# A twelve-layer perceiver kernel: the probability transposes of two cross attentions are moved ahead of the values on TensorE, and the turn of the result behind the added groups

## The chip, the cores and the metric

One Trainium2 chip, one of its cores. The metric is the device time of one execution in microseconds (us). Three runs of the kernel before took 2902.0 to 2906.33 us, with a median of 2902.53 us.

## The reference

The model has four layers of cross attention, attention and feed-forward on a state `x` of 128 rows by 256. The change touches the first two cross attentions alone. In both, a few queries attend to a long context of S2 = 12544 rows:

```python
# layer 0: 16 heads of 64; x is normalised, context is ctx_1024
k, v = split(context @ w_kv); q = x @ w_q
attn = softmax(q @ k.T * scale)            # 128 x 12544 for each head
out = relu((attn @ v) @ w_out1) @ w_out2   # then normalised, times gamma
# layer 1: 8 heads of 64; keys and values from the normalised context
# and, behind it, from the normalised x itself (128 more rows); masked
sim = where(mask, (q * scale) @ k.T * scale, -max)
out = layernorm((softmax(sim) @ v) @ Wo)
```

## The kernel before, in words

The program runs stages one after the other: `stage_l0_xattn` (its tensors are `l0x_...` in the profile) is the first cross attention, `stage_l1_xattn` (`l1x_...`) the second; two short stages lie between them. Both build one `ProjectedAttention` and run its per-engine loops.

The context is cut into 14 chunks of 896 rows (`NCH`, `CH`), 7 tiles of 128 each (`CT`). Heads go in pairs, so layer 0 has `P` = 8 pairs and layer 1 has 4. One step `m` is one pair of heads on one chunk: `M` = 8 x 14 = 112 steps in the first stage, 4 x 15 = 60 in the second, whose fifteenth chunk is the 128 rows of `x` (short steps). The engines run apart and meet at semaphores. Each engine's order is written by hand in `pe`, `act`, `dve`, `pool`.

In the loop of `pe` (TensorE) a step issues, in this order:

- `pe_keys` (L438): two halves of the keys of the next step, 6 fp32r products of 128x448 each (the three products of a high and a low part);
- `pe_scores` (L473): the scores of step m for both heads `a` = 0, 1. A head has 64 rows, so the two heads use the upper and the lower 64 rows of the array side by side; 12 weight loads of 64\*128;
- `pe_values` (L518): attention times values of step m-2, 7 tiles by 4 strips of 32 columns of the array, weight loads of 128\*32;
- `pe_transposes` (L494 for the first four tiles, L504 for the last three) of the probabilities of step m-1, head 1 first, then head 0: 14 transposes of 128x128;
- `pe_turn` (L525): one transpose that turns the result of step m-2;
- `pe_group` (L458): the groups that `self.plan` gives to this step, 0 to 6 of them, 6 fp32r products of 128x512 each: they make values from the context, and in the first stage also keys and values for layer 2 (`ContextSide`, "side");
- in the first stage `pe_sum` (L1045), 28 fp32 products, once in 8 steps.

Behind TensorE, ScalarE and VectorE empty PSUM. `act_keys` (L568, 128x448) and `dve_keys` (L677) make the high and low parts of the keys. `dve_max` (L691) takes the scores with the running maximum, `act_exp` (L593) the exponential. `act_turned` (L603) copies the first four transposed tiles of a head (512 columns) to SBUF and `dve_turned` (L714) the last three (384 columns). `dve_out` (L720) copies the values' result, `pe_turn` turns it, and `dve_acc` (L730) adds it to the accumulator, scaled by `act_alpha` (L610). `act_group` (L582) and the side's `act_in` (L908) empty the groups.

PSUM has eight banks: two pairs for the scores, `ps_kv` (two banks that keys, groups, sums and the transposes of head 1 take in turn; `pe_slot` waits until the bank's last user has been read), `ps_ta` for the first four tiles of head 0, `ps_tb` for its last three. The fourth quarter of `ps_tb` is `ps_o`, where the values and the turn write. So the transposes of head 0, the values and the turn share a bank, and semaphores "ptb0", "outT", "turn" and "acc" order them.

The end of a step's chain on the other engines is known by the semaphores "pta0", "pta1", "ptb0" and "ptb1" (copies of transposed tiles done), which `pe_values` waits for.

## Time and profile before

| what | value |
|---|---|
| median of three runs | 2902.53 us (2902.0 to 2906.33) |
| the profiled execution | 2897.6 us, its span 2895.9 us |
| mean granted TensorE clock over the span | 0.942 |
| busy over the span | TensorE 2611.0 us (90%), VectorE 1712.4 (59%), ScalarE 1378.4 (48%), GpSimd 676.6 (23%) |

PE is TensorE's products, PEld its weight loads, DVE VectorE, ACT ScalarE, POOL GpSimd. Lnnn is a line of the kernel. A row of a timeline merges like instructions that follow each other: its start, its length, xcount, and in square brackets the idle time of that engine ahead of it with what ended it; "issue" means that nothing the profile shows released it. A transpose counts as a product with a weight load of its own. A weight load's shape, as 64\*128 or 128\*32, is the rows and columns of the array that it uses. The ends of products are modelled, so starts are compared below, of weight loads above all.

### The profile page before, as it was taken

To read this page: it belongs to the slowest core of one execution; us is meant where nothing else is said; L and a number is where in the kernel's file an instruction comes from. 1 tells how busy PE (TensorE), PEld (TensorE's weight loads), DVE (VectorE), ACT (ScalarE), POOL (GpSimd) and SP (SyncE) were. 2 spreads that over 40 slices of the span, in tenths; PEclk is the share of its full clock that TensorE was granted. 3 is DMA by queue.
4 is the path that set the end of the run, shared out by engine and by line. 5 is a ranking of instruction groups with operands and counts; after the bars stand their busy time and mean duration, and the time that the engine had idled before them with its cause. 6 is when DMAs were issued, how large, how long until landed. Compare 5 with 4: busy or idle time off the path is not lost. (4 is left out here: it accounts for less than half of the span.)

```text
span 2895.9 us, 68705 instructions
## 1 busy us (share of the span) xinstructions
PE 2611.0 (90%) x25956; PEld 2216.5 (77%) x25956; DVE 1712.4 (59%) x4344; ACT 1378.4 (48%) x2583; POOL 676.6 (23%) x894
## 2 busy tenths in 40 slices
PE   7999999999999999996869999999665779999973
PEld 6888888888888888875758888888454567888852
DVE  4566565665656655665855655555553457666526
ACT  4555555555555555543635655555200114555531
POOL 1323123230232302220134455542010110010100
PEclk9999999999999999997989999999877789999985
DMA  4011110111101111004620111110426543444210
GB/s 159 14 53 40 52 52 14 52 40 52 52 14 52 40 53 40 14 23 183 216 81 34 65 65 65 65 69 2 184 81 237 206 159 101 131 129 129 65 34 19
DMA packets 65112, 227.22 MB, mean 78 GB/s; under 512 B 12300, under 2 KB 22240, under 8 KB 59328
## 3 DMA queue, kind: packets, MB, share of 16 engines
q1 hardware_dynamic: 62128, 209.63, 21.2%
q0 software_dynamic: 2304, 8.39, 0.8%
q8 instruction: 211, 3.46, 0.5%
q10 hardware_dynamic: 368, 4.92, 0.4%
q14 instruction: 101, 0.83, 0.1%
HBM read 196.85 MB, written 26.05 MB: 77 GB/s over the span
## 5 line engine op out<-in xcount | busy, mean ns | idle before, releaser
L458 PE MATMUL l0x_psum<-l0x_fast 128*128 128x512 f32 x1764 | 433.4, 398 | 3.5 <-DVE l0x_fast L671 2.3
L458 PEld LDWEIGHTS l0x_psum<-l0x_fast 128*128 128x128 f32 x1764 | 324.0, 189 | 69.7 <-DVE l0x_fast L671 2.6
L593 ACT ACTIVATE l0x_sbuf<-l0x_sbuf 128x896 f32<-128x896 f32 x224 | 233.4, 1042 | 231.4 <-DVE l0x_sbuf L691 231.4
L1592 ACT ACTIVATE ahead<-l3x_psum 128x512 f32<-128x512 f32 x392 | 221.0, 597 | 200.3 <-PE l3x_psum L1533 193.6
L1660 DVE CUSTOM_DVE_ANT_0 l3x_sbuf<-l3x_psum,key_bias,l3x_sbuf 128x896 f32<-128x896 f32 x224 | 249.5, 1150 | 94.0 <-PE l3x_psum L1515 78.2
L438 PE MATMUL l0x_psum<-l0x_fast 128*128 128x448 f32 x1344 | 293.4, 368 | 4.9 <-POOL l0x_fast L790 4.8
L438 PEld LDWEIGHTS l0x_psum<-l0x_fast 128*128 128x128 f32 x1344 | 252.6, 189 | 29.8 <-issue 5.0
L691 DVE CUSTOM_DVE_ANT_0 l0x_sbuf<-l0x_psum,l0x_sbuf 128x896 f32<-128x896 f32 x224 | 249.0, 1149 | 21.6 <-PE l0x_psum L473 21.6
L823 POOL TENSOR_TENSOR l0x_sbuf<-l0x_sbuf 128x2 f32<-128x2 f32 x112 | 32.3, 289 | 897.0 <-ACT l0x_sbuf L610 897.0
L677 DVE TENSOR_TENSOR l0x_fast<-l0x_psum,l0x_fast 128x448 fp32r<-128x448 f32 x224 | 136.8, 616 | 138.5 <-ACT l0x_fast L568 138.5
L1531 PE MATMUL l3x_psum<-l3x_fast,key_bias 128*128 128x256 f32 x784 | 208.9, 296 | 0.7 <-DVE l3x_fast L1670 0.7
L568 ACT ACTIVATE l0x_fast<-l0x_psum 128x448 fp32r<-128x448 f32 x224 | 120.5, 545 | 171.9 <-PE l0x_psum L438 171.9
L1533 PE MATMUL l3x_psum<-l3x_fast,last_keys 128*128 128x256 f32 x784 | 199.6, 284 | 0.0
L518 PE MATMUL l0x_psum<-l0x_sbuf 128*32 128x128 f32 x6272 | 195.7, 274 | 1.2 <-DVE l0x_sbuf L730 1.2
L518 PEld LDWEIGHTS l0x_psum<-l0x_sbuf 128*32 128x32 f32 x6272 | 165.6, 109 | 35.2 <-issue 33.7
L677 DVE TENSOR_TENSOR l1x_fast<-l1x_psum,l1x_fast 128x448 fp32r<-128x448 f32 (+1 forms) x116 | 69.9, 612 | 204.8 <-ACT l1x_fast L568 204.6
L593 ACT ACTIVATE l1x_sbuf<-l1x_sbuf 128x896 f32<-128x896 f32 (+1 forms) x120 | 120.0, 1000 | 115.0 <-DVE l1x_sbuf L691 115.0
L582 ACT ACTIVATE l0x_sbuf<-l0x_psum 128x512 f32<-128x512 f32 x196 | 117.7, 600 | 109.0 <-PE l0x_psum L458 108.9
L473 PE MATMUL l0x_psum<-l0x_fast 64*128 64x448 f32 x1344 | 167.4, 381 | 0.0
L1531 PEld LDWEIGHTS l3x_psum<-l3x_fast,key_bias 128*128 128x128 f32 x784 | 149.0, 190 | 22.4 <-issue 16.5
L933 DVE BATCH_NORM_STATS2 l0x_sbuf<-l0x_sbuf 128x6 f32<-128x256 f32 x98 | 41.9, 428 | 206.3 <-ACT l0x_sbuf L908 206.3
L714 DVE COPY l0x_sbuf<-l0x_psum 128x384 f32<-128x384 f32 x224 | 124.9, 558 | 58.7 <-PE l0x_psum L525 40.7
(703 smaller groups left out, 5314.9 us busy)
## 6 DMA issues: line engine op xcount, KB each, us to landing
ahead<-in_L_ffn_W SPq DMA_DIRECT2D x32, 1024.0 KB, 4.8
last_keys<-ctx_high SPq DMA_DIRECT2D x98, 224.0 KB, 3.3
l0x_sbuf<-in_ctxT SPq DMA_DIRECT2D x14, 896.0 KB, 6.2
l0x_sbuf<-in_ctx_rows SPq DMA_DIRECT2D x14, 896.0 KB, 4.5
ctx_high<-l0x_fast SPq DMA_DIRECT2D x14, 896.0 KB, 7.8
ctx_low<-l0x_fast SPq DMA_DIRECT2D x14, 896.0 KB, 10.3
soon<-in_ctxT SPq DMA_DIRECT2D x14, 896.0 KB, 5.0
ahead<-in_ctx_pairs SPq DMA_DIRECT2D x56, 224.0 KB, 3.6
```

The source lines that it names most:

```text
L438: mm = pe.matmul(ps[:, 0:width], self.wk[w][:, c, pr * T:(pr + 1) * T], x[:, c, lo:lo + width], start=(j == 0), stop=(j == len(products) - 1))
L458: mm = pe.matmul(ps[:, :], x[:, c, t * T:(t + 1) * T], weights[w][:, c, :], start=(j == 0), stop=(j == len(products) - 1))
L473: mm = pe.matmul(self.ps_s[a][:, i, 0:width], self.q[q][half, pr, :], self.k[k][half, m % 2, lo:lo + width], start=(j == 0), stop=(j == 2))
L518: mm = pe.matmul(self.ps_o[32 * c:32 * c + 32, :], self.v[:, m // 4 % 2, t, at:at + 32], self.pT[:, (2 * m + c // 2) % 4, t, :], start=(t ...
L593: act.activation(self.p[:, (2 * m + a) % 4, 0:width], self.sm[:, a, 0:width], ACT.Exp, scale=-1.0, bias=self.negm[:, n % 2, 2 * pr + a:2 * ...
L677: dve.tensor_tensor(self.k[1][:, m % 2, lo:lo + width], self.ps_kv[self.slot["k", m, i]][:, 0:width], self.k[0][:, m % 2, lo:lo + width].b ...
L691: dve.tensor_tensor_reduce(self.sm[:, a, 0:parts * width].rearrange("p (i c) -> p i c", i=parts), self.ps_s[a][:, 0:parts, 0:width], bias. ...
L714: dve.tensor_copy(self.pT[:, i % 4, 4:CT, :], cols(self.turned_banks(m, a)[1], CT - 4)).then_inc(s.sem(f"ptb{a}"), 1)
L1531: pe.matmul(ps_t[b][:, h * 2 * T:(h + 1) * 2 * T], bias[:, t * T:(t + 1) * T], eye[:, :, :].rearrange("p a t -> p (a t)"), start=True, sto ...
L1533: mm = pe.matmul(ps_t[b][:, h * 2 * T:(h + 1) * 2 * T], kst[g % 2][:, t * T:(t + 1) * T], qb[:, i % 2, :, :].rearrange("p a t -> p (a t)") ...
L1592: act.activation(p[:, u % R, :, :, :].rearrange("p h a t -> p (h a t)"), ps_t[slot["tiles", u]][:, :], ACT.Exp).then_inc(s.sem("p"), 1)
L1660: dve.tensor_tensor_reduce(junk[:, a, :].rearrange("p (i c) -> p i c", i=2), ps_s[a][:, :, 0:HALF], bias[:, n * CH:(n + 1) * CH].bitcast(F ...
```

## The change

On TensorE the transposes of step m-1 come directly behind the scores, head 0 first and then head 1, the values of step m-2 behind them, and the turn behind the groups. The last three tiles of head 0 are now copied by ScalarE (`act_turned_end`, ahead of the exponentials) and the first four by VectorE (`dve_turned`, between the two maxima); head 1 stays as it was, its last three tiles under the name `dve_turned_end`. The accumulation on VectorE goes to the beginning of the next step. The values wait, in addition, for ScalarE's copy of head 0's last three tiles of the step behind, since both use `ps_tb`.

```diff
@@ -496,7 +496,7 @@
         if self.tiles(n) > 4:
             if a == 0:
                 self.wait(pe, "ptb0", m)
-                self.wait(pe, "outT", m)
+                self.wait(pe, "outT", m - 1)
                 self.wait(pe, "acc", 2 * (m - 2) + 2)
             else:
                 self.pe_slot(pe, "tb", m, 1)
@@ -512,6 +512,7 @@
             pe.wait_ge(s.sem(f"ptb{a}"), self.tb_count(m + 1))
         pe.wait_ge(s.sem("v"), self.ready[m // 4])
         self.wait(pe, "acc", 2 * (m - 1) + 2)
+        pe.wait_ge(s.sem("ptb0"), self.tb_count(m + 2))
         for t in range(self.tiles(n)):
             for c in range(4):
                 at = pr % 4 * T + 32 * c
@@ -534,17 +535,17 @@
                 self.pe_keys(pe, m + 1, i)
             if m < self.M:
                 self.pe_scores(pe, m)
+            if 0 < m <= self.M:
+                self.pe_transposes(pe, m - 1, 0)
+                self.pe_transposes(pe, m - 1, 1)
             if m >= 2:
                 self.pe_values(pe, m - 2)
-            if 0 < m <= self.M:
-                self.pe_transposes(pe, m - 1, 1)
-                self.pe_transposes(pe, m - 1, 0)
-            if m >= 2:
-                self.pe_turn(pe, m - 2)
             if m == 0:
                 pe.wait_ge(s.sem("w_low"), 2 if self.side is None else 3)
             for use in self.plan.get(m, []):
                 self.pe_group(pe, use)
+            if m >= 2:
+                self.pe_turn(pe, m - 2)
             if self.side is not None and self.closes(m):
                 self.side.pe_sum(pe, m // self.P, self.pe_slot(pe, "sum", m // self.P, 0))
 
@@ -597,11 +598,18 @@
     def act_turned(self, act, m, a):
         s = self.s
         i, n = 2 * m + a, m // self.P
-        tiles = min(4, self.tiles(n))
         act.wait_ge(s.sem(f"ta_ps{a}"), m + 1)
         self.wait(act, "values", m - 1)
-        act.activation(self.pT[:, i % 4, 0:tiles, :], cols(self.turned_banks(m, a)[0], tiles),
-                       ACT.Copy).then_inc(s.sem(f"pta{a}"), 1)
+        tiles = min(4, self.tiles(n))
+        act.activation(self.pT[:, i % 4, 0:tiles, :], cols(self.turned_banks(m, a)[0], tiles), ACT.Copy).then_inc(s.sem(f"pta{a}"), 1)
+
+    def act_turned_end(self, act, m, a):
+        s = self.s
+        i, n = 2 * m + a, m // self.P
+        if self.tiles(n) > 4:
+            act.wait_ge(s.sem(f"tb_ps{a}"), m + 1)
+            self.wait(act, "values", m - 1)
+            act.activation(self.pT[:, i % 4, 4:CT, :], cols(self.turned_banks(m, a)[1], CT - 4), ACT.Copy).then_inc(s.sem(f"ptb{a}"), 1)
 
     def act_alpha(self, act, m):
         s = self.s
@@ -635,14 +643,14 @@
         for m in range(self.M + 2):
             for i in range(self.parts_of(m + 1)):
                 self.act_keys(act, m + 1, i)
+            if 0 < m <= self.M:
+                self.act_turned_end(act, m - 1, 0)
             if m < self.M:
                 self.act_exp(act, m, 0)
             if 0 < m <= self.M:
                 self.act_turned(act, m - 1, 1)
             if m < self.M:
                 self.act_exp(act, m, 1)
-            if 0 < m <= self.M:
-                self.act_turned(act, m - 1, 0)
             if 0 < m <= self.M:
                 self.act_alpha(act, m - 1)
             for use in self.plan.get(m, []):
@@ -706,10 +714,16 @@
     def dve_turned(self, dve, m, a):
         s = self.s
         i, n = 2 * m + a, m // self.P
+        tiles = min(4, self.tiles(n))
+        dve.wait_ge(s.sem(f"ta_ps{a}"), m + 1)
+        self.wait(dve, "values", m - 1)
+        dve.tensor_copy(self.pT[:, i % 4, 0:tiles, :], cols(self.turned_banks(m, a)[0], tiles)).then_inc(s.sem(f"pta{a}"), 1)
+
+    def dve_turned_end(self, dve, m, a):
+        s = self.s
+        i, n = 2 * m + a, m // self.P
         if self.tiles(n) > 4:
             dve.wait_ge(s.sem(f"tb_ps{a}"), m + 1)
-            if a == 0:
-                self.wait(dve, "turn", m)
             self.wait(dve, "values", m - 1)
             dve.tensor_copy(self.pT[:, i % 4, 4:CT, :], cols(self.turned_banks(m, a)[1], CT - 4)).then_inc(s.sem(f"ptb{a}"), 1)
 
@@ -738,7 +752,9 @@
         self.dve_weights(dve, self.wv, self.wv_raw, 2)
         if self.side is not None:
             self.dve_weights(dve, self.side.w, self.side_raw, 3)
-        for m in range(self.M + 2):
+        for m in range(self.M + 3):
+            if m >= 3:
+                self.dve_acc(dve, m - 3)
             if self.side is not None and m > 0 and self.closes(m - 1):
                 n = (m - 1) // self.P
                 self.side.dve_summed(dve, n, self.ps_kv[self.slot["sum", n, 0]])
@@ -746,14 +762,14 @@
                 self.dve_keys(dve, m + 1, i)
             if m < self.M:
                 self.dve_max(dve, m, 0)
+            if 0 < m <= self.M:
+                self.dve_turned(dve, m - 1, 0)
+            if m < self.M:
                 self.dve_max(dve, m, 1)
-            if m >= 2:
+            if 0 < m <= self.M:
+                self.dve_turned_end(dve, m - 1, 1)
+            if 2 <= m < self.M + 2:
                 self.dve_out(dve, m - 2)
-            if 0 < m <= self.M:
-                self.dve_turned(dve, m - 1, 1)
-                self.dve_turned(dve, m - 1, 0)
-            if m >= 2:
-                self.dve_acc(dve, m - 2)
             if m < self.M:
                 self.dve_diff(dve, m)
             if self.side is not None and m < self.M:
```

## Rows read from the trace of the kernel before

**Rows 1.** Busy us by stretch: PE, PEld, DVE, ACT, POOL (x instructions), PEclk, DMA share, GB/s

```profile
60.00:1270.00 1210.00, 1210.00 (x12202) 1031.69 (x12204) 746.53 (x2087) 651.38 (x1266) 303.17 (x481) 1.00 0.12 38
1515.00:2019.00 504.00, 504.00 (x5476) 429.42 (x5474) 288.74 (x623) 297.51 (x582) 236.63 (x214) 1.00 0.16 56
```

**Rows 2.** Waits of the weight loads: line, releaser, us in total, times, longest

```profile
PEld l0x_psum L473 <- issue: 34.0, 112, 0.3
PEld l0x_psum L518 <- issue: 33.7, 110, 0.3
...
PEld l0x_psum L494 <- issue: 22.3, 112, 0.3
```

**Rows 3.** Timeline, weight loads of one step: start, length, line, xcount [idle before]

```profile
701.97 1.12 PEld L473 LDWEIGHTS l0x_psum<-l0x_fast 64*128 64x128 f32 x12 [0.30 <-issue]
703.39 1.48 PEld L518 LDWEIGHTS l0x_psum<-l0x_sbuf 128*32 128x32 f32 x56 [0.30 <-issue]
705.07 0.42 PEld L494 LDWEIGHTS l0x_psum<-ident,l0x_sbuf 128*128 128x128 f32 x4 [0.20 <-issue]
...
706.55 0.14 PEld L525 LDWEIGHTS l0x_psum<-ident,l0x_sbuf 128*128 128x128 f32 x1
706.66 3.98 PEld L458 LDWEIGHTS l0x_psum<-l0x_fast 128*128 128x128 f32 x18
710.68 2.44 PEld L438 LDWEIGHTS l0x_psum<-l0x_fast 128*128 128x128 f32 x12
713.42 1.12 PEld L473 LDWEIGHTS l0x_psum<-l0x_fast 64*128 64x128 f32 x12 [0.30 <-issue]
```

**Rows 4.** Timeline, weight loads of step 1 of the first stage

```profile
40.89 1.12 PEld L473 LDWEIGHTS l0x_psum<-l0x_fast 64*128 64x128 f32 x12 [0.30 <-issue]
42.31 0.42 PEld L494 LDWEIGHTS l0x_psum<-ident,l0x_sbuf 128*128 128x128 f32 x4 [0.30 <-issue]
...
45.29 8.03 PEld L458 LDWEIGHTS l0x_psum<-l0x_fast 128*128 128x128 f32 x36 [1.46 <-ACT l0x_sbuf L603]
```

**Rows 5.** Timeline, weight loads of the last sum and the values behind

```profile
1289.87 1.42 PEld L1045 LDWEIGHTS l0x_psum<-l0x_sbuf 128*128 128x128 f32 x12
1291.41 1.48 PEld L518 LDWEIGHTS l0x_psum<-l0x_sbuf 128*32 128x32 f32 x56
```

**Rows 6.** Timeline, weight loads of a step with a sum

```profile
749.66 3.32 PEld L1045 LDWEIGHTS l0x_psum<-l0x_sbuf 128*128 128x128 f32 x28
752.90 2.33 PEld L438 LDWEIGHTS l0x_psum<-l0x_fast 128*128 128x128 f32 x12
755.53 1.12 PEld L473 LDWEIGHTS l0x_psum<-l0x_fast 64*128 64x128 f32 x12 [0.31 <-issue]
```

**Rows 7.** Timeline, all engines, step 1 of the first stage

```profile
42.81 0.49 PE L504 MATMUL l0x_psum<-ident,l0x_sbuf 128*128 128x128 f32 x3
...
43.62 1.04 ACT L593 ACTIVATE l0x_sbuf<-l0x_sbuf 128x896 f32<-128x896 f32 x1 [1.91 <-DVE l0x_sbuf L691]
...
44.66 0.58 ACT L603 ACTIVATE l0x_sbuf<-l0x_psum 128x512 f32<-128x512 f32 x1
```

**Rows 8.** Groups by shape, 60 to 1270 us: xcount, busy us, mean ns, idle before

```profile
L603 ACT ACTIVATE l0x_sbuf<-l0x_psum 128x512 f32<-128x512 f32 x214 | 127.4, 595 | 0.0
...
L568 ACT ACTIVATE l0x_fast<-l0x_psum 128x448 fp32r<-128x448 f32 x214 | 115.3, 545 | 162.8 <-PE l0x_psum L438 162.8
...
L714 DVE COPY l0x_sbuf<-l0x_psum 128x384 f32<-128x384 f32 x214 | 119.4, 558 | 56.4 <-PE l0x_psum L525 39.6 <-PE l0x_psum L504 16.8
...
L677 DVE TENSOR_TENSOR l0x_fast<-l0x_psum,l0x_fast 128x448 fp32r<-128x448 f32 x214 | 130.8, 616 | 127.2 <-ACT l0x_fast L568 127.2
...
L730 DVE SCALAR_TENSOR_TENSOR l0x_sbuf<-l0x_sbuf,l0x_psum 128x64 f32<-128x64 f32 x214 | 49.7, 274 | 0.0
```

**Rows 9.** Timeline, tail of the second stage: values and turn

```profile
2044.10 0.19 PEld L518 LDWEIGHTS l1x_psum<-l1x_sbuf 128*32 128x32 f32 x8 [0.82 <-ACT l1x_sbuf L603]
...
2044.96 0.14 PEld L525 LDWEIGHTS l1x_psum<-ident,l1x_sbuf 128*128 128x128 f32 x1 [0.27 <-DVE l1x_sbuf L720]
```

## The prediction

> **What bounds the kernel now.** I read the stage table first, then the waits of the weight loads, then the loads of one step in order of time. The granted clock is 1.00 (the 2.4 GHz level) in both stretches of the changed stages, and TensorE is busy in all of the 1210 and 504 us, VectorE in 62% and 57% and ScalarE in 54% and 59% [rows 1]. A busy TensorE isn't one at its peak, so the waits come next: the three largest of its weight loads in the first stage are released by nobody ("issue"), 0.30 us ahead of the scores (L473), 0.31 ahead of the values (L518), 0.20 ahead of the transposes (L494), 110 to 112 times each, and none is over 0.3 [rows 2]. A wait for another engine would vary from step to step; these don't.
>
> One step of three groups shows where they lie [rows 3]. I write S for scores, V for values, T for the fourteen transposes, G for the groups, K for the keys, and take distances from the first load of one block to the first of the next: S to V 1.42, V to T 1.68, T to turn 1.48, turn to G 0.11, G to K 4.02, K to the next S 2.74. The sum is 11.45 us. The gaps stand where the shape of the weight load changes: K is 128\*128, S 64\*128, V 128\*32, T 128\*128. Between T, turn and G, all 128\*128, there is none. So TensorE's own sequence sets the end, and the question is how often it changes shape: three times a step now (K-S, S-V, V-T), four times after (K-S, S-T, T-V, V-G).
>
> **The change, part by part.**
>
> *Order on TensorE.* Each new neighbourhood is priced by the nearest row.
> S to T: the first stage's step 1 has no values yet, so T stands directly behind S there: 42.31 - 40.89 = 1.42, with a gap of 0.30 [rows 4], as S to V now. The transposes of head 1, which need the two banks that the keys leave, came first there and waited for nothing, so placing them this early costs nothing.
> T to V: no step has it. Behind the sum (L1045, 128\*128 too) values came once: twelve loads of 0.19 in 1.42 are 11 spacings of 0.112, the last load starts at 1291.10, V at 1291.41, so 0.31 instead of 0.11 [rows 5]. T to V is then 1.48 + 0.20 = 1.68. From below, the spacing stays 0.11 and the price is nothing; from above, it is the 0.29 that leaving S costs (the 0.30 gap). I take 0.20, of the row whose two shapes are the same as here.
> V to G: as V to T, 1.68 [rows 3]; what comes before the gap is the same.
> G to turn: as G to K, 4.02. Turn to K: the sum, also a run of short fp32 products behind a group, takes 752.90 - 749.66 = 3.24 for 28 loads; less 27 spacings of 0.112 its first takes 0.22. K behind such a run then reaches S in 755.53 - 752.90 = 2.63 [rows 6].
> Sum after: 1.42 + 1.68 + 1.68 + 4.02 + 0.22 + 2.63 = 11.65, that is +0.20 us a step. Steps with full values: 2 to 111 and 2 to 55, 110 + 54 = 164, so +32.8 us. The number of groups cancels.
>
> *The added wait (V waits for "ptb0", which ScalarE now gives).* Behind V on TensorE stand G, turn and the next K. On step 1's clock [rows 4, 7]: the first run of last-three tiles (head 1's there, head 0's in the new order) ends at 42.81 + 0.49 = 43.30. ScalarE's copy of 384 columns isn't in the trace; 448 take 0.545 and 512 0.595 [rows 8], so 0.50 as the estimate and 0.595 as the upper bound. It ends at 43.85, and V may go 0.05 later (the copy at 44.66 + 0.58 released G at 45.29). V's own place is 42.31 + 1.68 = 43.99. Cost nothing, with 0.09 to spare; with 0.595 it would be 0.01 late.
>
> *The copy ahead of the exponential.* The exponential of head 0 began at 43.62 [rows 7]; it now begins behind that copy, near 43.87, and the copy of the first transposes of head 1 (now 44.66) near 44.91, done at 45.49. G needs that bank: released 45.54. G's own place is 43.99 + 1.68 = 45.67. Cost nothing, 0.13 to spare. If V no longer stood between, it would cost as in step 1, where G waited 1.46 us for this copy [rows 4].
>
> *VectorE.* It takes 512 columns instead of 384: 0.558 for 384 and 0.616 for 448 [rows 8] make some 0.67, +0.11 a step, and gives ScalarE 384 for 512. The accumulation goes to the head of the next step, ahead of the low halves of the keys; its two instructions take 0.46 a step (49.7 / 107), and VectorE sits idle 127.2 / 107 = 1.2 us a step just before those halves [rows 8]. Covered; without that idle time the maxima and then the exponential would come 0.46 later. The relaxed wait for "outT" frees nothing: no gap stands within T now [rows 3]. No DMA is moved.
>
> *The turn behind the groups.* With groups it is covered. Four full steps have none (110, 111; 54, 55): there the turn waits for VectorE's copy. In the tail the turn, released by that copy, starts 2044.96 - 2044.10 = 0.86 behind the first and 0.67 behind the end of the last of eight value loads [rows 9], instead of 0.31 behind the last one's start: some +0.45 each, 1.8 us. For the short steps and the last two passes of both stages I estimate another 2, since they already wait there.
>
> *Sum.* 32.8 + 4 = 36.8 on the profiled execution's 2897.6, 2934.4. The median of the runs shown, 2902.53, is 4.9 above that execution, so I forecast 2939 us.
>
> **The Trainium skill and the gaps.** Rows 3 alone could be read in another way, since S and V also stand behind the most waits. The Trainium skill's page "TensorEngine Tiling (Array Packing)", Key Properties, says that changing the tiling mode drains TensorE. By that rule the change has four drains for three and the sum is the one above; the rows of T behind S and V behind the sum agree (0.30, and 0.31 instead of 0.11). The page gives no size.
>
> **Rivals.**
> *The ScalarE chain decides.* The margins are 0.09 and 0.13 us. If the new copy starts or ends 0.24 late, V is 0.15 late in each of some 160 steps: +24 on top, 2963. The point is the first value load later than 1.68 behind the first transpose. For it: ScalarE must come round through its queue just then. Against: it was idle for 1.91 us ahead of that exponential [rows 7], and is in 41 to 46% of the stages [rows 1].
> *Faster: the gaps are the sequencer's way through waits, not changes of shape.* S stands behind four waits, V behind six, T's first behind two. Moved behind T, V's waits would be passed while T runs, as the waits within T are, which show no gap; V to G keeps 0.20, S to T falls to 0.20. A step is then 11.65 - 0.20 - 0.10 = 11.35: -0.10 in 164 steps, and +4, near 2890. It decides if T to V shows no gap. Against: T behind S has two waits and still 0.30 [rows 4]; G has two and none [rows 3].
> *No change: T to V is hidden.* The loads of V go in while T still runs, spacing 0.11; then a step is 11.45 and only the 4 us of the ends are left: 2906. Against: the 0.31 of rows 5.
> The Trainium skill's page "TensorE: Matmul & The Clock Gate", Architectural detail, says that TensorE's queue can pull weight loads ahead of running matmuls; that is what this last rival would need, and in rows 3 it shows between blocks of one shape alone.
>
> **How the numbers follow.** Forecast 0.76, ScalarE chain 0.13, faster 0.05, no change 0.05, the rest apart. A measurement of this kernel can tell about 0.2%, 5.8 us, from no change. The low end takes half of the T-to-V price (164 x 0.10 = 16, with the ends 20: 2922), the high end the upper bound (164 x 0.29 = 48, with the ends 52: 2954) and most of the first rival: 2922 to 2960. Slower 0.90, same 0.05, faster 0.05.
>
> **What would show it.** Right: four rows of "issue" gaps among the weight loads, near 0.30 (S), 0.30 (T), 0.17 (V), 0.20 (G); step periods 0.20 longer at every number of groups; no TensorE wait for L603 or the new copy in the middle of the stages; G to turn to K without VectorE as releaser. Wrong: V released by ScalarE's new copy line (first rival), V without a gap (second, third), or a period that grows only in some steps, which would be a queue and not a drain.

## The result, and the profile of the changed kernel

| | before | after |
|---|---|---|
| median of the runs taken together, us | 2902.27 (2900.97 to 2906.33) | 2941.78 (2941.74 to 2942.64) |
| profiled execution, its span, us | 2897.6, 2895.9 | 2942.64, 2940.9 |
| mean granted TensorE clock | 0.942 | 0.939 |

The change makes the kernel slower: 1.0134 times the time before, 95% interval 1.0117 to 1.0152, or +39.5 us. The forecast was 2939 us.

The first view of the changed kernel's profile is the page's busy time, its second the stage table that answers to [rows 1], over the stretches that the two stages now fill.

```profile
PE 2652.4 (90%) x25956; PEld 2217.8 (75%) x25956; DVE 1726.9 (59%) x4348; ACT 1362.6 (46%) x2579; POOL 669.4 (23%) x894
```

```profile
60.00:1290.00 1230.00, 1230.00 (x12188) 1028.32 (x12177) 754.23 (x2085) 641.39 (x1267) 296.85 (x480) 1.00 0.11 38
1540.00:2060.00 520.00, 520.00 (x5513) 431.77 (x5513) 295.77 (x627) 294.45 (x586) 235.87 (x213) 1.00 0.16 54
```

TensorE is still busy in all of both stretches, which are 20 and 16 us longer for practically the same 12188 and 5513 products; the clock is 1.00 in them as before. So the time did not go to another engine, nor to the clock in the middle of the stages. The waits of the weight loads answer to [rows 2]:

```profile
PEld l0x_psum L494 <- issue: 34.6, 111, 0.3
PEld l0x_psum L473 <- issue: 34.2, 111, 0.3
...
PEld l0x_psum L519 <- issue: 22.7, 112, 4.3
PEld l0x_psum L458 <- issue: 21.4, 108, 0.2
```

There are four rows of "issue" now where there were three: transposes (L494, 0.31 each), scores (L473, 0.31), values (L519, one of them 4.3 us, the others 0.17) and, new, the groups (L458, 0.20). One step of three groups, in the order of its weight loads, answers to [rows 3]:

```profile
713.38 1.12 PEld L473 LDWEIGHTS l0x_psum<-l0x_fast 64*128 64x128 f32 x12 [0.31 <-issue]
714.82 0.42 PEld L494 LDWEIGHTS l0x_psum<-ident,l0x_sbuf 128*128 128x128 f32 x4 [0.31 <-issue]
...
716.49 1.48 PEld L519 LDWEIGHTS l0x_psum<-l0x_sbuf 128*32 128x32 f32 x56 [0.17 <-issue]
718.17 3.95 PEld L458 LDWEIGHTS l0x_psum<-l0x_fast 128*128 128x128 f32 x18 [0.20 <-issue]
722.16 0.14 PEld L526 LDWEIGHTS l0x_psum<-ident,l0x_sbuf 128*128 128x128 f32 x1
722.39 2.33 PEld L438 LDWEIGHTS l0x_psum<-l0x_fast 128*128 128x128 f32 x12
725.03 1.12 PEld L473 LDWEIGHTS l0x_psum<-l0x_fast 64*128 64x128 f32 x12 [0.31 <-issue]
```

Scores to transposes 1.44, to values 1.67, to groups 1.68, to the turn 3.99, to the keys 0.23, to the next scores 2.64: a period of 11.65 us against 11.45. No wait for another engine stands in it. Step by step, from the first load of one block of scores to the next, the difference to the trace of before has a median of 0.19 us over the 111 steps of the first stage that have a next one, and of 0.22 over the second.

**Where the 45 us between the two profiled executions went.** The first stage is 24.6 us longer (22.1 in its steps, 2.5 in the tail behind the first load of its last scores), the second 16.7 (15.6 in its steps, 2.6 of them in step 1 alone, and 1.1 in its tail). The other 3.7 us lie outside both stages, in code that the change does not touch. The medians are 39.5 apart, so part of the 45 is that the execution of before was at the low end of its runs.

The two single losses, the first stage's tail and step 1 of the second, are the ones that the sum had no term for. In the first stage's last pass the values stand still for VectorE; the rows are the timeline of all engines there:

```profile
1320.22 0.26 DVE L974 SCALAR_TENSOR_TENSOR l0x_sbuf<-l0x_sbuf 128x98 f32<-128x98 f32 x1
1320.74 0.47 DVE L744 SCALAR_TENSOR_TENSOR l0x_sbuf<-l0x_sbuf,l0x_psum 128x64 f32<-128x64 f32 x2 [0.25 <-DVE l0x_sbuf L974]
1321.43 0.66 PEld L519 LDWEIGHTS l0x_psum<-l0x_sbuf 128*32 128x32 f32 x16 [4.28 <-issue]
1321.46 0.87 PE L519 MATMUL l0x_psum<-l0x_sbuf 128*32 128x128 f32 x12 [4.12 <-DVE l0x_sbuf L744]
```

The values wait for the accumulation of the step behind (L744), which now stands at the head of the next step and so behind the side's last row statistics (up to L974) on VectorE's queue. In the trace of before this wait was 1.39 us:

```profile
1295.52 0.47 DVE L730 SCALAR_TENSOR_TENSOR l0x_sbuf<-l0x_sbuf,l0x_psum 128x64 f32<-128x64 f32 x2
1296.10 1.51 PEld L518 LDWEIGHTS l0x_psum<-l0x_sbuf 128*32 128x32 f32 x56 [1.39 <-ACT l0x_sbuf L603]
```

The row puts it down to ScalarE's copy (L603), but the load begins 0.11 us behind the end of the accumulation (L730, 1295.52 + 0.47), so there too it was the accumulation that came last, only sooner, ahead of the row statistics. And in step 1 of the second stage TensorE's clock fell; the stage table of that step, with the clock in the third column from the right:

```profile
1524.00:1530.00 6.00, 2.31 (x18) 1.50 (x16) 3.84 (x8) 3.78 (x7) 1.41 (x2) 0.89 0.00 0
1530.00:1535.00 5.00, 4.92 (x12) 3.85 (x13) 0.59 (x4) 1.86 (x5) 3.08 (x4) 0.50 0.01 2
```

The 24 loads of groups in that step take 7.87 us (5.35 before) at the 1.2 GHz level, behind a stretch in which TensorE was busy for 2.31 of 6 us. In before TensorE is just as idle there (2.31 of the 6 us from 1500 to 1506) and the clock stays at 1.00, so that idleness alone does not settle it.

### The profile page after: what moved, and what is told of

It is laid out like the page before. It is cut to its first block and busy times, and to the rows that moved or that the text cites. A ratio compares the mean times of both kernels' runs of the same rounds, so it can differ in the third digit from the quotient of the medians.

```text
span 2940.9 us, 68703 instructions
## 1 busy us (share of the span) xinstructions
PE 2652.4 (90%) x25956; PEld 2217.8 (75%) x25956; DVE 1726.9 (59%) x4348; ACT 1362.6 (46%) x2579; POOL 669.4 (23%) x894
## 5 line engine op out<-in xcount | busy, mean ns | idle before, releaser
L458 PE MATMUL l0x_psum<-l0x_fast 128*128 128x512 f32 x1764 | 434.1, 398 | 3.6 <-DVE l0x_fast L679 2.3
L458 PEld LDWEIGHTS l0x_psum<-l0x_fast 128*128 128x128 f32 x1764 | 323.7, 188 | 89.1 <-issue 21.4
L438 PE MATMUL l0x_psum<-l0x_fast 128*128 128x448 f32 x1344 | 302.2, 374 | 4.5 <-POOL l0x_fast L806 4.4
L699 DVE CUSTOM_DVE_ANT_0 l0x_sbuf<-l0x_psum,l0x_sbuf 128x896 f32<-128x896 f32 x224 | 256.9, 1147 | 23.1 <-PE l0x_psum L473 22.1
L438 PEld LDWEIGHTS l0x_psum<-l0x_fast 128*128 128x128 f32 x1344 | 245.9, 189 | 30.3 <-issue 4.6
L839 POOL TENSOR_TENSOR l0x_sbuf<-l0x_sbuf 128x2 f32<-128x2 f32 x112 | 26.4, 236 | 930.5 <-ACT l0x_sbuf L618 930.5
L519 PE MATMUL l0x_psum<-l0x_sbuf 128*32 128x128 f32 x6272 | 197.4, 275 | 4.1 <-DVE l0x_sbuf L744 4.1
L583 ACT ACTIVATE l0x_sbuf<-l0x_psum 128x512 f32<-128x512 f32 x196 | 117.4, 599 | 157.2 <-PE l0x_psum L458 157.2
L519 PEld LDWEIGHTS l0x_psum<-l0x_sbuf 128*32 128x32 f32 x6272 | 167.2, 110 | 22.7 <-issue 22.7
L473 PE MATMUL l0x_psum<-l0x_fast 64*128 64x448 f32 x1344 | 168.0, 381 | 0.0
L438 PE MATMUL l1x_psum<-l1x_fast 128*128 128x448 f32 (+1 forms) x696 | 155.8, 373 | 7.5 <-POOL l1x_fast L806 7.5
L458 PE MATMUL l1x_psum<-l1x_fast 128*128 128x512 f32 x594 | 155.0, 408 | 3.2 <-ACT l1x_sbuf L604 2.2
L1549 PEld LDWEIGHTS l3x_psum<-l3x_fast,last_keys 128*128 128x128 f32 x784 | 150.0, 191 | 2.4
```

The costliest lines, as they stand in the source:

```text
L438: mm = pe.matmul(ps[:, 0:width], self.wk[w][:, c, pr * T:(pr + 1) * T], x[:, c, lo:lo + width], start=(j == 0), stop=(j == len(products) - 1))
L458: mm = pe.matmul(ps[:, :], x[:, c, t * T:(t + 1) * T], weights[w][:, c, :], start=(j == 0), stop=(j == len(products) - 1))
L473: mm = pe.matmul(self.ps_s[a][:, i, 0:width], self.q[q][half, pr, :], self.k[k][half, m % 2, lo:lo + width], start=(j == 0), stop=(j == 2))
L519: mm = pe.matmul(self.ps_o[32 * c:32 * c + 32, :], self.v[:, m // 4 % 2, t, at:at + 32], self.pT[:, (2 * m + c // 2) % 4, t, :], start=(t ...
L699: dve.tensor_tensor_reduce(self.sm[:, a, 0:parts * width].rearrange("p (i c) -> p i c", i=parts), self.ps_s[a][:, 0:parts, 0:width], bias. ...
L1549: mm = pe.matmul(ps_t[b][:, h * 2 * T:(h + 1) * 2 * T], kst[g % 2][:, t * T:(t + 1) * T], qb[:, i % 2, :, :].rearrange("p a t -> p (a t)") ...
```

## Experiments

The theory: a step costs 0.20 us more because TensorE's weight loads change shape four times in it, not three. Its rivals: the sequencer's way through waits makes the gaps; the new wait for ScalarE's copy holds the values; the new order, or the turn behind the groups, costs by itself. Two kernels (x_strip and x_full) add a product whose result is overwritten; the three whose names have "v128" leave out half of the values' products. The runs before beside them had medians from 2900.8 to 2902.4 us.

**x_turn: the turn behind the groups, and the accumulation one step later, on the kernel before.** In the last pass the accumulation stands ahead of the side's row statistics here.

```diff
-            if m >= 2:
-                self.pe_turn(pe, m - 2)
...
             for use in self.plan.get(m, []):
                 self.pe_group(pe, use)
+            if m >= 2:
+                self.pe_turn(pe, m - 2)
```

> The kernel before with one part of the change: the turn behind the groups, and with it the accumulation at the head of the next step. Theory (drains): three changes of shape as before, period 11.45, time 2902 to 2908 with a few us at the stages' ends. Rival (the turn between groups and keys, two engines' changes of product, is what costs): period 11.55 to 11.65, time 2920 to 2940.

Measured: 2904.02 us, ratio 1.0012 (1.0003 to 1.0022). The weight loads of a step:

```profile
702.10 1.12 PEld L473 LDWEIGHTS l0x_psum<-l0x_fast 64*128 64x128 f32 x12 [0.31 <-issue]
...
706.69 3.98 PEld L458 LDWEIGHTS l0x_psum<-l0x_fast 128*128 128x128 f32 x18
710.71 0.14 PEld L526 LDWEIGHTS l0x_psum<-ident,l0x_sbuf 128*128 128x128 f32 x1
710.93 2.33 PEld L438 LDWEIGHTS l0x_psum<-l0x_fast 128*128 128x128 f32 x12
713.56 0.50 PEld L473 LDWEIGHTS l0x_psum<-l0x_fast 64*128 64x128 f32 x6 [0.30 <-issue]
```

The period is 11.46, the change's median over the steps 0.00. The turn's place costs nothing where there are groups. The steps without groups are 0.85 to 1.02 us longer: the price of a turn that waits for VectorE's copy of head 0's last three tiles (this edit adds that wait to the turn) with nothing else to do. So the 0.20 of a step is not the turn's.

**x_strip and x_full: one more product ahead of the first group of each step, on 32 columns (its load 128\*32) or on the full 128.**

```diff
+        if first:
+            pe.matmul(ps[0:32, 0:T], self.ident[:, 0:32], self.ident[:, :], start=True, stop=True)
         products = [(x, w, c) for x, w in ...
```

> The kernel before with one more product ahead of the first group of each step, on a strip of 128 by 32 of the array, its result written over by the group. Two changes of shape are added in 164 steps. Theory (drains): against the same product on the full array (next run) about 0.40 us a step more, 55 to 70 us in all. Rival (gaps are the sequencer's way through waits): no more than 5 us against the next run, since no wait is added.

> Control for the run before: the same added product on the full 128 by 128 array, no change of shape. Both theories: its own two loads of 0.11 us in 164 steps, about 36 us, time 2930 to 2942, no new gap.

Measured, one run each: x_strip 2984.19, x_full 2936.36. In x_strip a step is 0.51 us longer, in x_full 0.20. First the loads of x_strip, then those of x_full:

```profile
712.25 0.14 PEld L527 LDWEIGHTS l0x_psum<-ident,l0x_sbuf 128*128 128x128 f32 x1
712.56 0.14 PEld L457 LDWEIGHTS l0x_psum<-ident 128*32 128x32 f32 x2 [0.17 <-issue]
712.90 5.32 PEld L460 LDWEIGHTS l0x_psum<-l0x_fast 128*128 128x128 f32 x24 [0.20 <-issue]
```

```profile
707.85 0.14 PEld L527 LDWEIGHTS l0x_psum<-ident,l0x_sbuf 128*128 128x128 f32 x1
707.96 0.30 PEld L457 LDWEIGHTS l0x_psum<-ident 128*128 128x128 f32 x2
708.18 3.96 PEld L460 LDWEIGHTS l0x_psum<-l0x_fast 128*128 128x128 f32 x18
```

The product of the same shape leaves no gap on either side; the narrow one has 0.17 ahead of it and 0.20 behind, the same two gaps as values behind transposes and groups behind values in the change. The two kernels are 47.8 us apart, where 55 to 70 were expected and 5 at most by the rival. Their difference of 0.31 us a step is less than I expected for two changes of shape: the wide product takes 0.22 of its own, the narrow one's loads 0.14, which lowers it by some 0.08.

**x_waits: the values' six waits given twice, on the kernel before.**

```diff
+        for _ in range(2):
             for a in range(2):
                 pe.wait_ge(s.sem(f"pta{a}"), m + 1)
...
```

> The kernel before with the six waits ahead of the values given twice. Theory (drains): the gap ahead of the values stays 0.31, time 2898 to 2907. Rival (gaps are the sequencer's way through waits): the gap grows to 0.5 or 0.6 and the time by 30 to 50 us.

Measured, one run: 2906.04 us. The values' gap, in the list of waits (L519 is the values' line here):

```profile
PEld l0x_psum L519 <- issue: 32.4, 106, 0.3
```

It is still 0.30 us, and the period is 11.45 (703.47 to 714.92). Six more waits that are already fulfilled cost nothing that shows; the gap is not the sequencer's way through them. The run is 5.2 us above the median of the runs before beside it; 2.7 us of what its trace has over that of before lie in step 1 of the second stage, at the fallen clock (see the last section).

**x_split: the change, with the values between the two heads' transposes.**

```diff
                 self.pe_transposes(pe, m - 1, 0)
-                self.pe_transposes(pe, m - 1, 1)
             if m >= 2:
                 self.pe_values(pe, m - 2)
+            if 0 < m <= self.M:
+                self.pe_transposes(pe, m - 1, 1)
```

> The changed kernel with the values between the transposes of head 0 and those of head 1, so that the added wait for ScalarE's copy has less cover; four changes of shape as in the changed kernel. Theory (the added wait is free in the changed kernel because seven more transposes cover it): values released by the new copy some 0.6 us late, and the groups by the copy of head 1's tiles some 0.5 late, period 12.3 to 12.9, time 3040 to 3140. Rival (the wait was never near the path): period 11.65, time 2942.

Measured, one run: 3157.72 us, 18 above the upper end of what was expected, with a period of 12.97 where there are three groups. Its largest waits of weight loads (L519 values, L458 groups, L605 ScalarE's copy of head 1's first four tiles):

```profile
PEld l0x_psum L519 <- issue: 82.8, 94, 0.9
PEld l0x_psum L458 <- ACT l0x_sbuf L605: 56.8, 95, 0.6
```

Without head 1's transposes between them, the values stand 0.88 us in each step for ScalarE's copy of head 0's last three tiles, 0.71 more than the gap of 0.17 in the change, and the groups 0.60. The added wait is free in the change only because head 1's transposes cover it. In each of 111 passes of the first stage the values' first load starts 0.113 us behind that copy's end here: that is how a load looks that this wait releases.

**x_vfirst: the values directly ahead of the scores, which leaves three changes of shape.** The edit also gives the wait for ScalarE's copy to the turn, puts VectorE's copy of the values' result between the two low halves of the keys, and moves the side's row statistics.

```diff
+            if m >= 2:
+                self.pe_values(pe, m - 2)
             if m < self.M:
                 self.pe_scores(pe, m)
             if 0 < m <= self.M:
                 self.pe_transposes(pe, m - 1, 0)
                 self.pe_transposes(pe, m - 1, 1)
-            if m >= 2:
-                self.pe_values(pe, m - 2)
```

> The changed kernel with the values put directly ahead of the scores instead of behind the transposes; copies, turn behind the groups and accumulation stay as changed. Theory (every change of the weight loads' shape drains TensorE): keys to values, values to scores, scores to transposes are three changes, so a step of three groups takes 11.45 us again and the time is 2902 to 2910; gaps of about 0.30, 0.20 and 0.30. Rival (the copies swapped between ScalarE and VectorE, or the turn behind the groups, cost the time): the period stays near 11.65 and the time near 2940.

Measured: 3165.07 us, ratio 1.0908 (1.0889 to 1.0926). A clear miss. The weight loads of a step:

```profile
701.13 1.48 PEld L518 LDWEIGHTS l0x_psum<-l0x_sbuf 128*32 128x32 f32 x56 [0.30 <-issue]
702.80 1.11 PEld L473 LDWEIGHTS l0x_psum<-l0x_fast 64*128 64x128 f32 x12 [0.20 <-issue]
704.22 0.42 PEld L494 LDWEIGHTS l0x_psum<-ident,l0x_sbuf 128*128 128x128 f32 x4 [0.31 <-issue]
...
707.29 2.60 PEld L458 LDWEIGHTS l0x_psum<-l0x_fast 128*128 128x128 f32 x12 [1.56 <-ACT l0x_sbuf L604]
```

The three gaps are there, as expected, and a fourth wait that I had not put into the sum: the groups stand 1.56 us for ScalarE's copy of head 1's first tiles (L604), because no values stand between transposes and groups any more. The median step is 1.56 us longer than before, which is that wait.

**x_vfirst2: the same with head 1's transposes first, ScalarE's copy of them ahead of both exponentials, and its copy of head 0's tiles behind both.** VectorE's two copies change places too.

```diff
-                self.pe_transposes(pe, m - 1, 0)
-                self.pe_transposes(pe, m - 1, 1)
+                self.pe_transposes(pe, m - 1, 1)
+                self.pe_transposes(pe, m - 1, 0)
...
             if 0 < m <= self.M:
-                self.act_turned_end(act, m - 1, 0)
+                self.act_turned(act, m - 1, 1)
             if m < self.M:
                 self.act_exp(act, m, 0)
-            if 0 < m <= self.M:
-                self.act_turned(act, m - 1, 1)
             if m < self.M:
                 self.act_exp(act, m, 1)
+            if 0 < m <= self.M:
+                self.act_turned_end(act, m - 1, 0)
...
```

> The values directly ahead of the scores as in x_vfirst, so that values and scores stand side by side and the load shape changes three times in a step, but now the second head's transposes go first again and ScalarE's copy of them (four tiles) stands ahead of both exponentials. Theory (the number of shape changes sets the price; x_vfirst lost its gain to the wait of the groups for ScalarE's copy, 1.56 us a step): the copy ends about 1.3 us behind the first transposes' load, which is before the groups' place, the groups no longer wait, period 11.40 to 11.50, time 2900 to 2912. Rival 1 (any order other than the one of before costs its 0.2 us a step, whatever the number of changes): period 11.6 to 11.7, time 2932 to 2945. Rival 2 (without the 1.68 us of the values behind them, the transposes' copies cannot be hidden in any order): the groups still wait 0.5 us or more, period over 11.9, time over 2980.

Measured: 3056.64 us, ratio 1.0528 (1.0511 to 1.0546); the median step is 0.75 us longer in the first stage. The wait for L604 is gone, as the theory had it, and the time is still not down, as the second rival had it. Two weight-load waits of the first stage, from 100 to 1250 us:

```profile
PEld l0x_psum L458 <- ACT l0x_sbuf L583: 43.2, 48, 0.9
PEld l0x_psum L526 <- issue: 34.1, 46, 1.8
```

Groups now wait for ScalarE to empty the bank of an earlier group (L583). The groups start 2.89 us behind the scores' first load (701.53 - 698.64 in its timeline) where they started 4.69 behind it [rows 3], and meet ScalarE still at its exponentials. Whatever the values no longer cover comes back as a wait. These two kernels do not test the count of shapes; they show what the values are worth as cover.

**x_v128_before and x_v128_after: the values on the full 128 columns, in the order of before and in that of the change.** All loads but the scores' then have one shape: two changes a step in either order.

```diff
-            for c in range(4):
-                at = pr % 4 * T + 32 * c
-                mm = pe.matmul(self.ps_o[32 * c:32 * c + 32, :], self.v[:, m // 4 % 2, t, at:at + 32],
-                               self.pT[:, (2 * m + c // 2) % 4, t, :], ...
+            at = pr % 4 * T
+            mm = pe.matmul(self.ps_o, self.v[:, m // 4 % 2, t, at:at + T],
+                           self.pT[:, (2 * m + t % 2) % 4, t, :], ...
```

> The kernel before with the values' 28 products on strips of 32 columns replaced by 7 products on the full 128 columns (each takes the probabilities of one head alone, so half of the values' products are left out): the same loads' time in one shape with transposes and groups, so two shape changes a step are left (keys to scores, scores to values) instead of three. Theory (number of changes): period 11.20 to 11.35, time 2862 to 2885. Rival (the order sets the time, not the shapes): 11.40 to 11.50, 2895 to 2910.

> The changed kernel with the same full-width products for the values (the same half left out): two shape changes a step (keys to scores, scores to transposes), as many as in x_v128_before, though the order is the change's. Theory (number of changes): within 0.05 us a step of x_v128_before, so 0 to 14 us above it over the whole program with the change's dearer ends, and below the time of the unchanged kernel: 2865 to 2898. Rival (the order behind the scores costs 0.20 us a step whatever the shapes): 33 to 45 us above x_v128_before.

Measured: 2889.68 (ratio 0.9956, 0.9942 to 0.997) and 2915.57 (1.0047, 1.003 to 1.0063), 25.9 us apart. Each lies above the theory's range (2862 to 2885, and 2865 to 2898): a step of x_v128_before is only 0.09 us shorter than before where 0.10 to 0.25 were expected, and its full-width loads take 1.64 us where the strips take 1.48. The distance of the two lies between the theories (0 to 14 and 33 to 45): 0.11 us a step remains for the order. The loads of x_v128_after and, below them, ScalarE's copy that the values wait for:

```profile
705.75 0.42 PEld L494 LDWEIGHTS l0x_psum<-ident,l0x_sbuf 128*128 128x128 f32 x4 [0.31 <-issue]
...
706.90 0.36 PEld L504 LDWEIGHTS l0x_psum<-ident,l0x_sbuf 128*128 128x128 f32 x3
707.38 1.64 PEld L518 LDWEIGHTS l0x_psum<-l0x_sbuf 128*128 128x128 f32 x14
708.93 3.94 PEld L458 LDWEIGHTS l0x_psum<-l0x_fast 128*128 128x128 f32 x18
```

```profile
706.77 0.49 ACT L611 ACTIVATE l0x_sbuf<-l0x_psum 128x384 f32<-128x384 f32 x1 [1.80 <-PE l0x_psum L504]
```

The gap ahead of the groups is gone, and no idle time is marked ahead of the values (they stand 0.12 us behind the transposes' last load, 706.90 + 0.36); yet transposes to values is 1.63 where fourteen transposes to the turn take 1.53 in x_v128_before. In all 111 passes the values' load comes 0.113 us behind the copy's end, the sign of x_split. So the added wait holds them here. In the change itself that distance is 0.162 us (the median; 0.156 to 0.165): is a part of the 0.20 there this wait too?

**x_early and x_v128_early: head 0's last three transposes ahead of its first four, so that this copy ends earlier,** in the change and in x_v128_after.

```diff
+        for part in (1, 0) if a == 0 else (0, 1):
+            if part == 0:
                 for t in range(min(4, self.tiles(n))):
...
+            elif self.tiles(n) > 4:
```

> The changed kernel with head 0's last three transposes ahead of its first four, so that ScalarE's new copy, for whose end the values wait, starts and ends about 0.35 us earlier; nothing else moves. In the change the values' first load starts 0.162 us behind that copy's end, against 0.113 in x_split and in x_v128_after, where the copy visibly holds it. Theory A (as predicted: the added wait is hidden by 0.05 us and transposes to values costs 0.20 for its shape alone): spacing transposes to values stays 1.66 to 1.69, period 11.63 to 11.66, time 2936 to 2945. Theory B (the added wait is part of that 0.20): the spacing falls to 1.53 to 1.63, period 11.50 to 11.60, time 2916 to 2934.

> The same edit on x_v128_after (half of the values' products left out, full width). There the values' first load starts 0.113 us behind the end of ScalarE's new copy in every step. If that wait is all that stands between it and x_v128_before (0.11 us a step), transposes to values falls from 1.63 to about 1.53, the period from 11.47 to 11.35 to 11.38, and the time from 2915.6 to 2892 to 2900, 3 to 10 us above x_v128_before for the ends. If the order costs 0.11 of itself, period 11.45 to 11.48 and time 2912 to 2919.

Measured: x_early 2941.10 (ratio 1.0136, 1.0119 to 1.0153), x_v128_early 2891.55 (0.9963, 0.9949 to 0.9977). The first fence is the timeline of x_early (702.5 to 706 us), with its copy (L614) and its values (L521), the second the weight loads of x_v128_early:

```profile
703.31 0.31 PEld L506 LDWEIGHTS l0x_psum<-ident,l0x_sbuf 128*128 128x128 f32 x3 [0.31 <-issue]
...
703.89 0.50 ACT L614 ACTIVATE l0x_sbuf<-l0x_psum 128x384 f32<-128x384 f32 x1 [1.36 <-PE l0x_psum L506]
...
704.99 1.04 PEld L521 LDWEIGHTS l0x_psum<-l0x_sbuf 128*32 128x32 f32 x40 [0.17 <-issue]
```

```profile
706.71 1.11 PEld L473 LDWEIGHTS l0x_psum<-l0x_fast 64*128 64x128 f32 x12 [0.30 <-issue]
708.13 0.31 PEld L506 LDWEIGHTS l0x_psum<-ident,l0x_sbuf 128*128 128x128 f32 x3 [0.31 <-issue]
...
709.61 1.64 PEld L520 LDWEIGHTS l0x_psum<-l0x_sbuf 128*128 128x128 f32 x14
711.18 2.62 PEld L458 LDWEIGHTS l0x_psum<-l0x_fast 128*128 128x128 f32 x12
...
716.70 1.12 PEld L473 LDWEIGHTS l0x_psum<-l0x_fast 64*128 64x128 f32 x12 [0.31 <-issue]
```

In x_early the copy ends 0.60 us ahead of the values (704.99 against 703.89 + 0.50), and transposes to values is still 1.68, with the same gap of 0.17, and the time is that of the change, as theory A said. The added wait has no part in the 0.20. In x_v128_early the same edit takes transposes to values from 1.63 to 1.48, with no gap, and the time to 1.9 us above x_v128_before, just under the 2892 to 2900 that were expected. This step of two groups takes 9.99 us, one of two groups in x_v128_before 10.01:

```profile
709.76 1.12 PEld L473 LDWEIGHTS l0x_psum<-l0x_fast 64*128 64x128 f32 x12 [0.30 <-issue]
...
719.77 1.12 PEld L473 LDWEIGHTS l0x_psum<-l0x_fast 64*128 64x128 f32 x12 [0.30 <-issue]
```

By the medians the step of x_v128_early is 0.03 us the shorter in both stages. With as many changes of shape, the new order costs nothing in a step.

**x_ends: the change with step 1 in the old order of heads, and the accumulation ahead of the row statistics in the last pass.**

```diff
+            if self.side is not None and m == self.M + 1:
+                self.side.dve_rows_end(dve)
...
-                self.pe_transposes(pe, m - 1, 0)
-                self.pe_transposes(pe, m - 1, 1)
+                for a in (1, 0) if m == 1 else (0, 1):
+                    self.pe_transposes(pe, m - 1, a)
```

> The changed kernel with two ends mended: in step 1 head 1's transposes go first, as before, and at the end of the first stage the accumulation comes ahead of the row statistics on VectorE. Theory: steps 2 and on stay at 11.65; step 1 of the second stage falls from 17.83 to about 15.3 us and the first stage's end by about 2.5, together 4 to 5 us, time 2936 to 2938. Rival (these ends are covered by something else, or the clock falls there in any case): no more than 1 us.

Measured: 2935.38 us, ratio 1.0123 (1.0106 to 1.014): 34.6 us above its own runs of before, where the change is 39.5 above. The intervals of the two ratios overlap, so the gain rests on the trace. From the first load of the last scores to the stage's last load the first stage now takes 0.6 us less than in the trace of before, where the change takes 2.5 more; the wait of 4.28 is 0.93:

```profile
1318.77 1.51 PEld L519 LDWEIGHTS l0x_psum<-l0x_sbuf 128*32 128x32 f32 x56 [0.93 <-issue]
```

Step 1 of the second stage stays 2.2 us longer although its transposes have their old order, so that half of what was expected did not come; the clock fell there too. So the tail was the queue order on VectorE, and step 1 is not the order of the heads. No kernel that does the whole work was faster than the kernel before.

## Why the prediction was right

Direction, size and mechanism of the main term came out as forecast; the ends were too small.

*What bounds the kernel.* TensorE's own sequence, in both kernels: no wait for another engine stands in the middle of the stages. One argument for it does not hold, though: that a wait for another engine would vary from step to step. In x_split the groups wait 0.60 us for ScalarE in step after step, and the values' distance to its copy is the same 0.113 us in 111 passes. What settles it are x_waits, x_early and the kernels with fewer changes of shape.

*Order on TensorE.* Each neighbourhood came within 0.04 us of its price: S to T 1.44 (1.42 said), T to V 1.67 (1.68), V to G 1.68 (1.68), G to turn 3.99 (4.02), turn to K 0.23 (0.22), K to S 2.64 (2.63). The period is 11.65, as said. The weakest price, 0.20 for T to V from a single row [rows 5], was the right one of its range of 0 to 0.29. That shape and not order makes it is shown by x_v128_before and x_v128_early, where the order costs nothing, and x_strip against x_full, where a product costs more by its shape. If one change costs c and full-width values cost w more than strips, before to x_v128_before (one change less) gives c - w = 0.09 and the change to x_v128_early (two less: 0.19 + 0.12) gives 2c - w = 0.31, so c = 0.22 and w = 0.13, an estimate from the medians of the first stage's steps that takes every change to cost the same. The second stage's medians (0.05 and 0.31) would give 0.26 and 0.21; they differ by up to 0.03 between kernels of one order (0.22 in the change, 0.19 in x_early and x_ends), so c is known as 0.2 and no closer. The steps' sum, 110 x 0.19 + 54 x 0.22 = 32.8, is the one forecast.

The Trainium skill's page "TensorEngine Tiling (Array Packing)", Key Properties, says that a change of the tiling mode drains TensorE; by that rule, if each drain takes about the same, steps with equal numbers of changes and no other wait take equal times, and these runs agree (x_v128_before and x_v128_early are 0.03 us a step apart). It gives no size; the runs give about 0.2 us here.

*The added wait* cost nothing, as said, with 0.05 us to spare where I had said 0.09 (0.162 against 0.113): the copy takes 0.49 us (0.50 said), but where it holds them the values follow its end by 0.113 us, and the sum had 0.05 from the groups' row (in x_split the groups do follow ScalarE's other copy by 0.051 us, in 109 passes). x_early shows that it could go altogether without a gain. It is free only under the 0.20 of the change of shape and the 0.8 of head 1's transposes: without the first it costs 0.14 (x_v128_after against x_v128_early), without the second 0.71 (x_split).

*The copy ahead of the exponential* cost nothing. What it was said to cost without V between, 1.46, was measured as 1.56 in x_vfirst, whose expectation had left it out.

*VectorE.* The 512-column copy takes 0.69 us (0.67 said) and hides. "The accumulation is covered" was right for the steps and wrong for the last pass: there the row statistics stand on the same queue, which the prediction left out, and the tail grew by 2.5 us.

*The turn behind the groups.* Steps 110 of the first stage and 54, 55 and 56 of the second, which have no groups, are 0.45, 0.42, 0.44 and 0.28 us above the 0.2 to 0.22 of the others, 1.6 together; 1.8 was said, for 111 in place of 56 (111 is in the tail here). For the rest of the ends I had estimated 2; the tails (2.5 and 1.1) and step 1 of the second stage (2.6) make 6.2. This is the term that was too small.

*The rivals.* ScalarE's chain does not decide: no wait of TensorE on L604 or L612 in the middle of the stages. The sequencer's waits do not make the gaps (x_waits). T to V is not hidden: its gap is 0.17 in x_early too, where nothing else could hold it. That 2939 is only 2.8 us low although the ends were 4 too small is luck of the runs' spread.

## What to carry to other kernels

When TensorE is the bound, list the shapes of the weight loads in order of issue and count where they change; a new order that adds one change can cost it in every step (some 0.2 us here), however free all its waits are. Price it by a row of the same two shapes, not by the order's distance from the old one. Then ask for each block that moves what it covered where it stood, and look at the first and last pass by themselves, where a queue that is harmless in the loop has nothing behind it.

## What the runs showed of the hardware that was not expected

The granted clock fell to 0.50, the 1.2 GHz level, for some 3 to 7 us in step 1 of the second stage, in the profiled executions of the change, x_ends, x_early, x_v128_after, x_v128_early, x_split, x_vfirst and x_vfirst2, and of x_waits, whose instructions stand in the order of before; it stayed at 1.00 there in before, x_turn, x_strip, x_full and x_v128_before. In that step TensorE waits for low halves of the keys and for ScalarE, in before (2.80 and 1.64 us) as in the change (1.82 and 2.40). The step is 2.0 to 2.7 us longer where the clock fell in the kernels without other waits. x_waits shows that the change's order is not needed for it, though every kernel with that order or one near it had it; what decides stays open, and whether it also moves single runs of the kernel before was not tried.

A wait that does hold a load need not be named in the list of waits: in x_v128_after the values stand idle for only 0.12 us, which no list of waits here marks (0.17 is the shortest in the brackets of a row here), and only the constant 0.113 us between a copy's end and the load, the same in 111 passes, gave it away. Nor need the name be right: the 1.39 us of the last values in before are put down to ScalarE, and end 0.11 us behind VectorE.
